# Softmax denominators on four tiles of 32 columns, and half the reciprocals, in a fused attention and expert layer

### What is the reference?

```python
h = layernorm(x) * (1 + ca) + sa
q, k, v = split(h @ W_qk + b_qk), h @ W_v + b_v          # 8 heads of 64
attn = softmax(q @ k.T / 8)                              # 1024 x 1024 per head
o = (attn @ v)                                           # 1024 x 512
y = layernorm(o @ W_out + b_out, gamma, beta)
x = x + ga * (y + h) / sqrt(2)                           # gates ga, gb held at least 0.25 from zero
h = layernorm(x) * (1 + cb) + sb
x = x + gb * (h @ W_lin.T + b_lin + two_best_experts(h))  # 8 experts of rank 4
```

### What was edited?

For units 0 to 5 the denominators are made in four column tiles of 32 (head by half of the queries), 256 queries each, so that all distinct values stand in 128 partitions x 256 columns. ScalarE copies only these 256 columns. VectorE inverts them in two pieces of 128 columns, both in part 1, into a new buffer `den_inv`. The sync engine's queue then copies each block of 32 rows twice into `rden`, to fill the 64 rows of its head: eight transfers of 32 x 256 a unit, issued ahead of that unit's transfer of the row maxima. GpSimd's product waits for the transfers. Unit 6 keeps the two tiles of 64 columns, the copy of 512 columns and four reciprocals, written to `rden` as before; unit 7 has a path of its own, which isn't changed.

```diff
+        den_inv = sb("den_inv", [P, BANK // 2])
...
+        QT = P // 4
+        def quarter(head, half):
+            return slice((2 * head + half) * QT, (2 * head + half + 1) * QT)
+        def query_half(half):
+            return slice(half * (BANK // 2), (half + 1) * (BANK // 2))
...
+            def spread(n):
+                wait(sp, inv_made, 2 * (n + 1))
+                wait(sp, o_made, n)
+                for head in range(2):
+                    for half in range(2):
+                        for i in range(2):
+                            row = head * DH + i * QT
+                            sp.dma_start(rden[row:row + QT, query_half(half)], den_inv[quarter(head, half), :]).then_inc(rden_landed, 16)
...
             for n in range(1, NU):
+                if n >= 2:
+                    spread(n - 2)
                 maxima(n)
...
             def normalize(n):
                 wait(pool, o_copied, n + 1)
-                wait(pool, rden_made, (n + 1) * IT)
+                wait(pool, rden_landed, (n + 1) * 128)
...
             def den_copy(n):
                 wait(act, den_mm, n + 1)
-                wait(act, rden_made, n * IT)
-                A.copy(den_sb[:], ps_misc).then_inc(den_copied, 1)
+                wait(act, inv_made, 2 * n)
+                some = slice(0, BANK if n == LAST - 1 else BANK // 2)
+                A.copy(den_sb[:, some], ps_misc[:, some]).then_inc(den_copied, 1)
...
             def reciprocal(n, i):
                 wait(dve, den_copied, n + 1)
-                if i == 0:
-                    wait(dve, o_made, n)
+                wait(dve, rden_landed, n * 128)
                 at = slice(i * P, (i + 1) * P)
-                V.reciprocal(rden[:, at], den_sb[:, at]).then_inc(rden_made, 1)
+                if n < LAST - 1:
+                    V.reciprocal(den_inv[:, at], den_sb[:, at]).then_inc(inv_made, 1)
+                else:
+                    if i == 0:
+                        wait(dve, o_made, n)
+                    V.reciprocal(rden[:, at], den_sb[:, at]).then_inc(rden_made, 1)
...
-                if 1 <= n < LAST and part in (1, 3):
-                    reciprocal(n - 1, part - 1)
+                if 1 <= n < LAST and part == 1:
+                    reciprocal(n - 1, 0)
...
-                if 1 <= n < LAST and part in (1, 3):
-                    reciprocal(n - 1, part)
+                if 1 <= n < LAST and part == 1:
+                    reciprocal(n - 1, 1)
...
             def denominators(n):
                 wait(pe, *sums_before(n * JT + JT - 1))
+                if n < LAST - 1:
+                    for head in range(2):
+                        for half in range(2):
+                            at = slice(head * BANK + half * (BANK // 2), head * BANK + (half + 1) * (BANK // 2))
+                            row = quarter(head, half)
+                            mm = T.matmul(ps_misc[row, 0:BANK // 2], ones[:, 0:QT], prob_sum[n % 2][:, at], start=True, stop=True,
+                                          tile_position=(0, row.start))
+                    mm.then_inc(den_mm, 1)
+                    return
```

More of the change, by code:

```diff
@@ L263, in build_adaln @@
             "cols_mm", "exp_done", "weighed", "summed", "late_summed"))
-        den_mm, den_copied, rden_made, o_copied, o_made, out_mm, y_added, dve_own = (sem(n) for n in (
-            "den_mm", "den_copied", "rden_made", "o_copied", "o_made", "out_mm", "y_added", "dve_own"))
+        den_mm, den_copied, inv_made, rden_made, rden_landed, o_copied, o_made, out_mm, y_added, dve_own = (sem(n) for n in (
+            "den_mm", "den_copied", "inv_made", "rden_made", "rden_landed", "o_copied", "o_made", "out_mm", "y_added", "dve_own"))
         y_rest_made, shift_mm, y_turned, x2_made, x2b_made, xn2_made, h2_turned, h2_made, fused_mm, fused_read = (sem(n) for n in (
@@ L809, in reciprocal @@
                 wait(dve, den_copied, n + 1)
-                if i == 0:
-                    wait(dve, o_made, n)
+                wait(dve, rden_landed, n * 128)
                 at = slice(i * P, (i + 1) * P)
-                V.reciprocal(rden[:, at], den_sb[:, at]).then_inc(rden_made, 1)
+                if n < LAST - 1:
[4 more added lines that the diff above has]
+                    V.reciprocal(rden[:, at], den_sb[:, at]).then_inc(rden_made, 1)
             def normalize(n):
                 wait(dve, o_copied, n + 1)
-                wait(dve, rden_made, (n + 1) * IT)
+                wait(dve, rden_made, IT)
                 wait(dve, out_mm, n)
@@ L1360, in _ @@
                 if part == 3 and n == LAST:
-                    pe.wait_ge(rden_made, (LAST - 1) * IT + 1)
+                    pe.wait_ge(rden_made, 1)
                     for i in range(2):
```

### What did one profiled run look like?

One profiled execution on the slowest core, in us unless ns is written; L12 is line 12 of the kernel. 1 busy time (PEld: TensorE's weight loads), 2 busy tenths in 40 slices (PEclk: granted clock), 3 DMA queues, 4 the chain that ended last, 5 costly groups with the idle time before them and its releaser, 6 DMA issues.

```text
span 225.9 us, 3352 instructions; the slowest of 8 cores (224.5 to 225.9 us)
## 1 busy us (share of the span) xinstructions
PE 215.8 (96%) x1198; PEld 114.5 (51%) x1198; DVE 167.6 (74%) x364; ACT 102.4 (45%) x143; POOL 162.1 (72%) x91
## 2 busy tenths in 40 slices
PE   7999998999999999999999899999999999999993
PEld 3675566555545554555354345444454445537451
DVE  2896974876987587758798878677866796289974
ACT  2577575554634543464336334652453346421210
POOL 4146544888699979786978879899979999990022
PEclk9999999999999999999999999999999999997699
DMA  5630000000000000000000000000000000000002
GB/s 111 166 99 4 0 0 0 3 2 0 0 3 1 1 0 3 1 0 0 3 1 0 0 4 1 0 3 1 0 0 4 1 0 3 0 1 0 0 0 93
DMA packets 4495, 2.88 MB, mean 13 GB/s; under 512 B 1992, under 2 KB 3968, under 8 KB 4480
## 3 DMA queue, kind: packets, MB, share of 16 engines
q1 hardware_dynamic: 3760, 2.55, 4.4%
q10 hardware_dynamic: 720, 0.14, 0.3%
HBM read 2.13 MB, written 0.52 MB: 12 GB/s over the span
## 4 chain that ended last, share of the span: by engine, by line
PE 86%; DVE 8%; issue 2%; ACT 2%; POOL 1%; DVEq 0%; POOLq 0%; ACTq 0%
PE psum L1164 26%; PE psum L1145 17%; PE psum L1117 9%; PE psum L1154 6%; PE psum L1244 5%; PE psum L1178 3%; DVE mx L796 3%; PE psum L1072 3%; PE psum L1172 2%; PE psum L1079 2%; PE psum L1073 1%; PE psum L1238 1%; PE psum L1228 1%; DVE q_lo L788 1%; PE psum L1249 1%
## 5 line engine op out<-in xcount | busy, mean ns | idle before, releaser
L449 POOL TENSOR_TENSOR prob_sum<-prob_sum,probs 128x1024 f32<-128x1024 f32 x46 | 109.6, 2382 | 23.3 <-ACT probs L550 19.4
L796 DVE TENSOR_REDUCE mx<-psum 128x2 f32<-128x1024 f32 x64 | 77.8, 1221 | 29.1 <-PE psum L1117 28.7
L550 ACT ACTIVATE probs<-psum 128x1024 f32<-128x1024 f32 x64 | 62.3, 1024 | 68.7 <-PE psum L1154 68.7
L1164 PE MATMUL psum<-probs,v 128*64 128x512 f32 x256 | 62.2, 605 | 0.0
L1164 PEld LDWEIGHTS psum<-probs,v 128*64 128x64 f32 x256 | 15.4, 136 | 30.7 <-issue 24.8
L1117 PE MATMUL psum<-k_hi,q_hi 64*128 64x512 f32 x128 | 29.0, 451 | 1.2 <-DVE mx L796 0.9
L1145 PE MATMUL psum<-q_hi,k_hi 64*128 64x512 f32 x128 | 25.9, 400 | 0.0
L813 DVE RECIPROCAL rden<-den_sb 128x128 f32<-128x128 f32 x28 | 25.9, 935 | 0.0
L1145 PE MATMUL psum<-q_lo,k_hi 64*128 64x512 f32 x128 | 25.4, 390 | 0.0
L1145 PE MATMUL psum<-q_hi,k_lo 64*128 64x512 f32 x128 | 25.4, 390 | 0.0
L1154 PE MATMUL psum<-m_rows,minus 64*128 64x512 f32 x128 | 25.4, 388 | 0.0
(11 more groups left out here) (219 smaller groups left out, 249.7 us busy)
## 6 DMA issues: line engine op xcount, KB each, us to landing
x_sb<-in_x SPq DMA_DIRECT2D x2, 256.0 KB, 4.7
wmod_sb<-in_wmod SPq DMA_DIRECT2D x1, 256.0 KB, 3.2
w_stage<-in_w_v SPq DMA_DIRECT2D x1, 256.0 KB, 3.8
wo_sb<-in_w_out SPq DMA_DIRECT2D x1, 256.0 KB, 3.7
out<-x2b SPq DMA_DIRECT2D x2, 128.0 KB, 1.9
out<-w_stage SPq DMA_DIRECT2D x2, 128.0 KB, 1.9
m_rows<-mT SPq DMA_DIRECT2D x14, 2.0 KB
w_stage<-in_w_qk SPq DMA_DIRECT2D x1, 192.0 KB, 3.3
```

Source lines behind the costliest of these rows:

```text
L449: G.tensor_tensor(total, so_far, probs[(n * JT + t) % RING][:], ALU.add).then_inc(summed, 1)
L550: A.activation(probs[j % RING][:], scores(j).rearrange("p k n -> p (k n)"), ACT.Exp, scale=SCALE).then_inc(exp_done, 1)
L796: V.tensor_reduce(mx2[:, i % 2, :, i // 2], rows_banks(r), AX, ALU.max).then_inc(rows_max, 1)
L1164: mm = T.matmul(ps_o[head * DH:(head + 1) * DH, :], v[:, t, h * DH:(h + 1) * DH], probs[j % RING][:, head * BANK:(head + 1) * BANK], start ...
```

### What were the times without the change?

| what | before |
|---|---|
| device time, 3 runs | median 230.4 us (227.34 to 258.97) |
| the profiled execution: time | 228.26 us |
| its span on the slowest core | 225.9 us (cores: 224.5 to 225.9) |
| TensorE matmul busy | 215.8 us, 96% |
| VectorE busy | 167.6 us, 74% |
| GpSimd busy | 162.1 us, 72% |
| ScalarE busy | 102.4 us, 45% |
| chain that ended last, by engine | TensorE 86%, VectorE 8%, issue 2%, ScalarE 2% |

### Faster or slower?

New time over old: 0.9956, so close to no change.

| what | before | after |
|---|---|---|
| device time, median of 15 runs each | 229.13 us | 227.55 us |
| ratio, 95% interval | | 0.9956 (0.9934 to 0.9977) |
| span of the profiled execution, slowest core | 225.9 us | 225.2 us |
| TensorE matmul busy | 215.8 us | 213.7 us |
| VectorE busy | 167.6 us | 157.2 us |

The kernel became 0.44% faster, 1.0 us (0.5 to 1.5 us): the forecast direction, about half of the forecast 2.0 us. The ratio compares undisturbed executions only, so it is not the quotient of the two medians.

What follows compares the result with a forecast made beforehand. TensorE was taken to bound the stretch; 1.8 us from its shorter denominators and 0.2 from VectorE, transfers costing nothing, made 2.0 us less: 228.3 to 226.3 us. The stated forecast was 226.5 us, range 223.0 to 230.0.

Steps and rivals of the forecast that it cites:

- Where the change acts: Attention stretch, 70 to 205 us: TensorE bounds it, waiting only 2.3 us for another engine; only its work or waits count.
- the 0.2 us that the forecast still gave VectorE: VectorE loses two reciprocals of 0.94 us in each of six units, 11.3 us; only 0.2 us counted as gain.
- the size of the shorter matmuls: TensorE's denominators: four tiles of 32 columns side by side take 0.43 us instead of 0.86, in each of six units.
- allowance of 0.35 us: TensorE, over all units: 1.8 us counted of 5 x 0.43 = 2.15, since more weight loads follow one another.
- unit 4: TensorE there waits 0.9 us for VectorE's mx (row maximum), so one saving of 0.43 us is lost.
- TensorE's waits for VectorE: They hang on row maxima and q_lo, which wait for matmuls and not for a reciprocal; 0.2 us counted.
- list of TensorE's waits: Profile rows for 70 to 205 us: TensorE waits only 2.3 us for another engine, 0.9 of it in unit 4.
- The transfers: Eight issues from 106.9 us end near 111.7, ahead of the maxima at 114.0 and GpSimd's product at 121.1; cost nothing.
- The strongest way to the slower side: TensorE's denominators: tiles don't overlap, 1.7 us a unit, 5 us more, about 233 us; slower by over 2%: chance 0.05.

### Why was the prediction right in kind and twice too large?

**The main cause.** The whole gain is TensorE's shorter denominators. With the old matmuls put back and all else changed, the kernel took 0.9994 of the time before; with only the new matmuls put into the kernel before, 0.9939 (0.9914 to 0.9964). In units 0 to 6 of the attention (a unit is one pair of heads by 512 queries, some 20 us) the change saves 1.22 us, the matmuls alone 1.27, all the rest alone 0.00. It is about half of the forecast because a unit saves 0.29 us and not 0.43, and because unit 1 saves hardly anything.

**Where the change acts: right.** The forecast said that TensorE bounds this stretch and that only what leaves TensorE moves the end. 12 reciprocals of 0.94 us fewer, and copies of 256 instead of 512 columns, were worth nothing. Of the 0.2 us that the forecast still gave VectorE nothing came.

**The step that failed: the size of the shorter matmuls.** The forecast took the denominators of a unit from 0.86 to 0.43 us, since four tiles of 32 columns would run side by side. They do: the profile shows eight instructions of 0.39 us each (the median) in a stretch of 0.64. But on the chain they take 0.57 us, so each unit saves 0.29 and not 0.43. The missing 0.14 us comes with the four tiles of 32, not with the shorter matmuls: with tiles of 64 columns and 256 queries, which leaves out half of the sums, the denominators took the forecast 0.43 us on the chain, and the stretch from the weighing to the next score rows took 0.96 us instead of 1.10. Of it 0.10 is the change of form: the weighing ahead (TensorE's products of exponentials and values) uses tiles of 64 columns, and the first instruction on tiles of 32 starts 0.53 us after the last weighing pair, where one on tiles of 64 starts 0.43 us after it. The Trainium skill, TensorEngine Tiling (Array Packing), section Key Properties, says that changing the tiling mode, not just the tile, drains TensorE. The later start here agrees with it. Whether the other 0.04 us is the form too, or the count of eight instructions in place of four, no run tells.

The kernel before paid for no change between the weighing and the denominators, but it paid for others, and the forecast could have read the price there. The same two instructions of the score rows take 0.23 us on its chain behind instructions of their own form, and 0.43 behind the denominators (start us, us, what):

```profile
76.78 0.23 PE psum L1117 x2
...
78.88 0.86 PE psum L1172 x4
79.73 0.43 PE psum L1117 x2
```

An estimate from these rows, 0.20 us for one more change in each unit, would have left 0.23 of the 0.43 us. The forecast's allowance of 0.35 us over all units, given to weight loads, was half of the 0.70 us that five times 0.14 make. Whether weight loads have a part in it stays open: on tiles of 64 columns they begin 0.43 us ahead of their first matmul, on tiles of 32 only with it.

**Lost savings: one foreseen, one not.** The forecast wrote off unit 4, where TensorE waits for a row maximum. That held: the wait grew from 0.9 to 1.2 us, and the unit took 21.88 us before and after. There VectorE's copy of 40 columns takes 2.37 us, from 122.42 to 124.79, beside an addition of GpSimd from 122.32 to 124.75. This was read from the trace only; no run took the copy away. Unit 1 was not foreseen: it gained 0.09 us instead of 0.29. VectorE's two products of a single column there took 2.27 us, ending within 0.1 us of GpSimd's 2.37 us addition, and the row maximum behind them ended 5.6 us after the unit's first exponential, before the change and after it, however early TensorE came. With these products' second operand given as a scalar per partition they took 0.32 us and the unit gained another 0.24 us: that these products took the saving is shown. The forecast had argued that TensorE's waits for VectorE hang on row maxima and q_lo (the low part of the queries), which wait for matmuls and not for a reciprocal; true, but in unit 1 the row maximum waited for neither. Its list of TensorE's waits began at 70 us, and these products run at 58; but no wait of TensorE is listed there in the kernel before either. What did show there was VectorE's own row:

```profile
57.86 2.26 DVE L751 TENSOR_TENSOR modT<-modT,gate_t 128x1 f32<-128x1 f32 x2
```

**The sum.** Four units at 0.29 us and one at 0.09 make 1.25 us, beside the measured 1.22 in the units and 1.0 (0.5 to 1.5) in device time. The forecast counted 1.8 for TensorE, five times 0.43 less the allowance of 0.35, and 0.2 for VectorE. From 5 x 0.43 = 2.15 us to the 1.25, the four tiles of 32 take 0.70 and unit 1 another 0.20. The 226.5 us that it stated lie 0.2 above what its own sum gives, without a reason.

**The transfers: right.** Eight issues were reckoned to end near 111.7 us; they ended at 111.75 in the one stretch read, the row maxima's transfers went out at 114.00 instead of 114.01, and with transfers and halved reciprocals but the old matmuls the time did not move.

**The strongest way to the slower side did not happen.** Had the four tiles run one after another, the denominators would have taken 1.7 us; they took 0.57.

### What carries over to other kernels?

Take a narrower tile form for what it streams, less the change of form at either end: here 0.43 us of columns was saved on paper and 0.29 in fact. Look in the trace for what an instruction takes behind its own form and behind another (0.23 and 0.43 us here) before you count such a saving. Work removed from an engine that the bounding engine isn't waiting for was worth nothing here, though 10 us of it vanished from the page. When a stretch of the bounding engine gets shorter, look unit by unit for the one place where another engine then comes last; totals hide it.

### What had not been expected

- VectorE instructions on one column lasted up to 2.45 us, ending with an addition of GpSimd on 128x1024 values that ran beside them; with a scalar operand in place of a second tensor two of them took 0.32 us together. The Trainium skill, SBUF — State Buffer, section "Summary: rules for kernel authors", says that where a VectorE instruction has two inputs from SBUF and a GpSimd instruction reads SBUF, the second one to issue is fully blocked until the first finishes. The trace of unit 1 agrees: the first product began 0.19 us after the addition and ended 0.02 us behind it. With 256 queries on tiles of 64 columns, the instruction that took 2.45 us begins 0.02 us ahead of the addition on the core shown, and within 0.03 us of it, ahead or behind, on all eight: too close to tell which came first.
- Such a hold depends on tenths of a microsecond. With the stretch at the denominators 0.14 us shorter still (256 queries on tiles of 64 columns, half of the sums left out), GpSimd's addition started within 0.03 us of an instruction of VectorE instead of 0.13 us behind it; that instruction took 2.45 instead of 0.21 us, and the kernel with less work was slower than the one before, 1.0031 (1.0013 to 1.0050).
